# A pre-norm attention and mixture-of-experts layer on one core: constant products taken out of the first step, one product moved in every step, and the last step's opening put in another order

## The chip, the core and the metric

The kernel runs on one NeuronCore of a Trainium2 chip. The metric is the device time of one execution in microseconds (us), the median of several runs. Each engine (PE for matrix products, DVE, ACT, POOL, and SP, which here only issues DMA transfers) has a program of its own, works through it in order, and waits for the others on semaphores.

## What is computed

One transformer layer over 16 sequences of 256 tokens with 128 channels, in float32. The attention has 16 heads of 8 channels, is causal, and turns queries and keys by an angle that depends on the head. The feed-forward part computes all 6 experts for every token and weighs the two best.

```python
x = x + attention(layernorm(x), W_attn, b_attn, W_proj, b_proj)   # softmax(q k^T / sqrt(8)) v, causal
h = layernorm(x)
w, idx = top_k(h @ Wg + bg, 2); w = softmax(w)                    # two of six experts per token
y = gelu(h @ W1[e] + b1[e]) @ W2[e] + b2[e]                       # every expert e
x = x + sum_e combine(w, idx)[e] * y[e]
```

## The kernel before

**Steps.** The sequences are taken in pairs, 512 tokens each, in eight steps, 0 to 7. Step p does the attention of pair p, the feed-forward part of pair p-1, and the projections of pair p+1. Step 0 has no feed-forward part, and step 7 (`more` is False) prepares no further pair. Behind step 7 stands the feed-forward part of pair 7 alone. The order of the work on each engine is written out by hand: `step` of each engine for steps 1 to 7, and a list of its own for step 0 at the end of the program of PE.

**Units of the attention.** A pair has 20 score units (`score`, 10 for each of its two sequences; each fills a PSUM bank with q k products of small tiles, lines 1152 and 1158), 10 value units (`value`, line 1176), and 6 units of row maxima for each sequence (`maxima`, lines 1117 and 1124, reduced by DVE in line 815). ACT takes the exponential of each score unit (`exp`, line 629). POOL adds the exponentials up over the keys (`add_keys`, line 537), and PE finishes these sums in `row_sums`. `max_rows` transposes the maxima, ACT copies them to `maxT` (line 614), and SP's `shift` (line 436) writes them into `q_stack` as extra rows, so that the score products come out with the maximum already taken off. The scores 0 and 10, first of their sequence, wait for that transfer. There are two score banks, so a score unit waits for the exponential two units before it.

**Units of the feed-forward part.** `up(f, n)`, n from 0 to 11, makes half of an expert's hidden values by three products of 512 columns (line 1243), in two banks taken in turn; it waits until `gelu` (ACT, line 647) has emptied the bank, so up n waits for GELU n-2. `lower(f, e)` multiplies back (line 1258) and DVE adds the weighted result up (`weigh`, line 931). `gate_logits` (line 1214) starts the choice of the experts; DVE turns the logits into weights (`gate_top`, `gate_weights`), PE transposes these (`weight_rows`, line 1223), ACT copies them (line 657), PE multiplies them by the second bias (`base`, line 1230), and DVE adds that to the residual (`base` of DVE, line 925). Up 1 waits until DVE has read the logits, which lie in the same bank. Exponential and GELU are in different function tables of ACT, and each change between them is an instruction of its own (ACT_TABLE_LOAD).

**Around score 10.** In step p, PE does lower 1, scores 10 and 11, ups 4 and 5, the row sums of the first sequence, scores 12 and 13, and ups 6 and 7. ACT does exponentials 8 to 11, a table load, GELUs 4 to 7, another load, and exponentials 12 and 13. Up 6 waits for GELU 4.

**Step 0.** With no feed-forward part, PE's list puts `warm(n)` between the attention units: n products of constants (`fill`, 128x128 by 512 columns, line 1267), whose result nobody reads. Ten of them are `warm(2)`, from maxima unit 3 of the second sequence on; behind them stand a `warm(6)` ahead of `project(0)` and a `warm(12)` ahead of `transpose_x2(0)`. SP issues `shift(0, 0, 0)` and then `values(0, 0)`, which loads `v_diag`, the operand of the value units (line 418); value 0 waits for it.

**The last step's opening.** In all steps PE opens with `gate_logits`, values 0 to 2, scores 4 and 5, and maxima; then follow `weight_rows`, up 0, `base`, up 1, and ups 2 and 3 between maxima 3 to 5. In the same place ACT copies the weight rows, loads the GELU table, and does GELUs 0 to 3.

Of the kernel before, what the change touches and what calls it, by code (L numbers as in the profile page):

```python
# [75 lines left out]
NMAX = len(MAX_UNITS)  # L76
# [44 lines left out]
def layer_program(nc, x, w_attn, b_attn, w_proj, b_proj, wg, bg, w1, b1, w2, b2, const, out):  # L121
    with ExitStack() as ctx:
# [243 lines left out]
        def _(sp):  # L366
# [42 lines left out]
            def values(p, buf):  # L409

                sp.wait_ge(v_out, 16 * p + 16)

                sp.wait_ge(stack_in, STACK_DMA * p + STACK_DMA)
                if p < 2:
                    sp.wait_ge(v_zero, p + 1)
                reuse(sp, pv, NVP * (p - 1))
                for i in range(G):
                    sp.dma_start(v_diag[buf][KB * i:KB * i + KB, :, D * i:D * i + D, :].rearrange("s n d g -> s n (d g)"),
                                 v_dram[p % 2][:, KB * i:KB * i + KB].rearrange("(n s) c -> s n c", s=KB)).then_inc(v_in, 16)

            def front(p):

                for n in range(3):
                    for m in range(2):
                        if p < 2 and m == 0 and n > 0:
                            continue
                        write_part(sp, p, n, m)
                sp.wait_ge(v_ready, p + 1)
                sp.dma_start(v_dram[p % 2].rearrange("(t s) c -> s t c", s=P), v_tok[:, :, :]).then_inc(v_out, 16)

            def shift(p, buf, b):

                sp.wait_ge(maxT_ready, 2 * p + b + 1)
                for hf in range(2):
                    at = HALF * hf + DATA
                    sp.dma_start(q_stack[buf][at:at + 3, :, b * T:b * T + T].rearrange("n (hp i) t -> n hp i t", i=2),
                                 maxT[3 * HPH * hf:3 * HPH * hf + 3 * HPH, :, b * T:b * T + T]).then_inc(shift_in[b][hf], 16)
# [23 lines left out]
            stack(0, 0, slice(0, T), slots=slice(HS // 2, HS))  # L461
            stack(0, 0, slice(T, TOK), done=late_in)
            front(1)
            shift(0, 0, 0)
            values(0, 0)
            stack(1, 1)
            load_again(0)
            sp.wait_ge(base_zero, 2)
# [126 lines left out]
        def _(act):  # L595
# [5 lines left out]
            def front_qk(p, n):  # L601

                ready, parts, ps = ((q_ps, q_parts, up_ps[1]), (k_ps, k_parts, up_ps[0]))[n]
                if n == 0:
                    reuse(act, parts_out, PARTS_DMA * p)
                act.wait_ge(ready, p + 1)
                nc.scalar.activation(parts[:, 0, :], ps[:, :], ACT.Identity, bias=bqk[:, n:n + 1]).then_inc(qk_first, 1)
# [31 lines left out]
            def touch_gelu():  # L639

                nc.scalar.activation(act_pad[:, :], wait_act[:, :], ACT.Gelu)

            def gelu(p, n, banks=up_ps):
                act.wait_ge(hid_ps, NCH * p + n + 1)

                reuse(act, y_ps, E * p + (n - HIDS) // CH + 1 if n >= HIDS else E * (p - 1) + (n - HIDS + NCH) // CH + 1)
                nc.scalar.activation(hidden[:, n % HIDS, :], banks[n % len(banks)][:, :], ACT.Gelu, bias=b1_col[:, n:n + 1]).then_inc(gelus, 1)  # L647
# [7 lines left out]
            def weight_rows(p):  # L655
                act.wait_ge(combT_ps, p + 1)
                nc.scalar.activation(combT[:, :], down[0:BASE, :], ACT.Copy).then_inc(combT_ready, 1)
# [7 lines left out]
            def step(p, more, prev=True):  # L665
                f = p - 1
                if more:
                    front_x(p + 1)
                first_sums(p, 0)
                exp(p, 4)  # L670
                if prev:
                    gate_exp(f)
                exp(p, 5)
                if more:
                    front_qk(p + 1, 0)
                if more:
                    front_qk(p + 1, 1)
                if prev:
                    weight_rows(f)
                    touch_gelu()  # L680
                    for n in range(4):
                        gelu(f, n)
                exp(p, 6)
                exp(p, 7)
                max_rows(p, 1)
                for n in range(8, 12):
                    exp(p, n)
                if prev:
                    for n in range(4, 8):
                        gelu(f, n)  # L690
                exp(p, 12)
                exp(p, 13)
                first_sums(p, 1)
                for n in range(14, NSP):
                    exp(p, n)
                if prev:
                    gelu(f, 8)
                    gelu(f, 9)
                if more:
                    max_rows(p + 1, 0)  # L700
                if prev:
                    gelu(f, 10)
                    gelu(f, 11)
                if more:
                    exp(p + 1, 0)
                    exp(p + 1, 1)
                first_half(p)
                if more:
                    exp(p + 1, 2)
                    exp(p + 1, 3)  # L710
# [42 lines left out]
            f = PAIRS - 1  # L753
# [7 lines left out]
        def _(dve):  # L761
# [173 lines left out]
            def step(p, loads, more, prev=True, ahead=False):  # L935
                f = p - 1
                if not ahead:
                    maxima(p, 1, 0, 1)
                if prev:
                    gate_top(f)  # L940
                if not ahead:
                    maxima(p, 1, 1, 2)
                if prev:
                    gate_weights(f)
                if more:
                    front_qk(p + 1, 0)
                    front_qk(p + 1, 1)
                if more:
                    front_v(p + 1)
                maxima(p, 1, 2, 3)  # L950
                if prev:
                    base(f)
                maxima(p, 1, 3, NMAX)
                max_cut(p, 1)
                if prev:
                    weigh(f, 0)
                if prev:
                    weigh(f, 1)
                if loads:
                    front_stats(p + 2)  # L960
                outputs(p, 0)
                if loads:
                    front_norm(p + 2)
                if more:
                    maxima(p + 1, 0, 0, 1)
                if prev:
                    weigh(f, 2)
                if more:
                    maxima(p + 1, 0, 1, NMAX)
                    max_cut(p + 1, 0)  # L970
                else:
                    add_keys(p, 1)
                outputs(p, 1)
                if prev:
                    weigh(f, 3)
                residual(p)
                if more:
                    weigh(f, 4)
                layernorm_apply(xn2, x2, moments2, rstd2, x2_rstd, p).then_inc(xn2_ready, 1)
                weigh(f, 5 if more else 4)  # L980
                second_half(p)
                if not more:
                    weigh(f, 5, banks=spare_down)
# [64 lines left out]
            f = PAIRS - 1  # L1048
# [16 lines left out]
        def _(pe):  # L1065
# [200 lines left out]
                for n in range(count):  # L1266
                    mm(ps[:, :], fill[:, 0:P], fill[:, :], start=True, stop=True)  # L1267

            def step(p, buf, more, prev=True, ahead=False):
                f = p - 1  # L1270

                if more:
# [26 lines left out]
                if prev:  # L1299
                    up(f, 3)  # L1300

                score(p, buf, 6)
                score(p, buf, 7)
                maxima(p, buf, 1, 5, NMAX)
# [6 lines left out]
                value(p, buf, 4)  # L1311
                if prev:
                    lower(f, 1)
                score(p, buf, 10)
                score(p, buf, 11)
                if prev:
                    up(f, 4)
                    up(f, 5)
                row_sums(p, 0)

# [103 lines left out]
            score(0, 0, 1)  # L1424
            pe.wait_ge(bias_cols, 2)
            maxima(0, 0, 1, 3, 4, banks=two_max)
            warm(2)
            score(0, 0, 2)
            score(0, 0, 3)
            value(0, 0, 0)  # L1430
            maxima(0, 0, 1, 4, 5, banks=two_max)
            warm(2)
            score(0, 0, 4)
            score(0, 0, 5)
            value(0, 0, 1)
            maxima(0, 0, 1, 5, NMAX, banks=two_max)
            warm(2)
            score(0, 0, 6)
            value(0, 0, 2)
            score(0, 0, 7)  # L1440
            warm(2)
            max_rows(0, 1)
            value(0, 0, 3)
            score(0, 0, 8)
            score(0, 0, 9)
            maxima(1, 1, 0, 0, 1, banks=two_max)
            warm(2)
            value(0, 0, 4)
            maxima(1, 1, 0, 1, 2, banks=two_max)
            score(0, 0, 10)  # L1450
            score(0, 0, 11)
            warm(2)
            maxima(1, 1, 0, 2, 3, banks=two_max)
            row_sums(0, 0)
            score(0, 0, 12)
            score(0, 0, 13)
            warm(2)
            maxima(1, 1, 0, 3, 4, banks=two_max)
            value(0, 0, 5)
            score(0, 0, 14)  # L1460
            score(0, 0, 15)
            warm(2)
            maxima(1, 1, 0, 4, 5, banks=two_max)
            value(0, 0, 6)
            score(0, 0, 16)
            score(0, 0, 17)
            warm(2)
            maxima(1, 1, 0, 5, NMAX, banks=two_max)
            value(0, 0, 7)
            score(0, 0, 18)  # L1470
            score(0, 0, 19)
            value(0, 0, 8)
            warm(2)
            max_rows(1, 0)
            value(0, 0, 9)
            row_sums(0, 1)
# [70 lines left out]
```

## Time and profile before

| what | us |
|---|---|
| median of 3 runs | 462.01 |
| lowest and highest of them | 460.21, 464.36 |
| the profiled execution's own time | 464.41 |
| its span, first to last instruction | 462.6 |
| PE busy in the span | 422.6 (91%) |

The profile is of one execution. Its times count from the start of its span, and 1.8 us lie around the span. The mean granted clock of PE was 0.967 of full speed. It has two levels, 1.2 and 2.4 GHz, which the windows show as 0.50 and 1.00. The profile names an instruction by the line of the program and by the tiles that it writes and reads; a wait stands in brackets behind the instruction that waited, with what released it.

### The profile page before, as it was taken

Reading aid. Unit: us, or ns where it says so; the run is one execution under the profiler, and the core shown is the slowest. Engines: PE = TensorE matmul, PEld = TensorE weight load, DVE = VectorE, ACT = ScalarE, POOL = GpSimd, SP = SyncE. Lnnn points to the kernel's source line nnn. Section 1 sums busy time; section 2 is a strip of 40 time slices with the busy share of each in tenths; the row PEclk is TensorE's granted clock in tenths of the full one; section 3 lists DMA queues with packets and bytes.
Section 4 is the critical chain, followed back from the end, with each engine's and each line's share of the span. In section 5 each row is a group of like instructions: output and inputs, shape, how many; then the busy total and the mean of one; then the engine's idle time right before and its main releaser. Section 6 shows DMA issues by size and latency. Waiting matters only on the chain.

```text
span 462.6 us, 18435 instructions
## 1 busy us (share of the span) xinstructions
PE 422.6 (91%) x7720; PEld 301.5 (65%) x7720; DVE 315.1 (68%) x902; ACT 240.0 (52%) x388; POOL 175.9 (38%) x179
## 2 busy tenths in 40 slices
PE   8687887997999999999999999999999799899997
PEld 3333444575776768676767777576867577576887
DVE  5666577556788568957788668857787358646754
ACT  2212432466456674658467665457467565467251
POOL 3623752441634362533443362524354162420100
PEclk9987989799999999999999999799999999899999
DMA  6995510165025611363026602363016501000000
GB/s 206 295 277 132 129 48 5 36 191 123 4 72 135 192 26 49 92 187 93 4 72 171 169 9 67 87 185 82 10 44 168 166 15 34 20 5 3 1 23 25
DMA packets 58024, 42.22 MB, mean 91 GB/s; under 512 B 19871, under 2 KB 56254, under 8 KB 56382
## 3 DMA queue, kind: packets, MB, share of 16 engines
q1 hardware_dynamic: 57054, 40.33, 32.2%
q8 instruction: 61, 1.00, 1.0%
q10 hardware_dynamic: 896, 0.79, 0.5%
q14 instruction: 13, 0.11, 0.1%
HBM read 23.41 MB, written 17.30 MB: 88 GB/s over the span
## 4 chain that ended last, share of the span: by engine, by line
PE 59%; DVE 14%; issue 7%; DMA 6%; ACT 6%; POOL 4%; SPq 3%; ACTq 1%; DVEq 0%; POOLq 0%
PE down L1258 15%; PE up L1243 11%; PE att L1176 6%; DVE neg_max L815 5%; DMA q_stack<-maxT 4%; PE score L1158 3%; POOL p_sum L537 3%; PE max L1117 3%; PE max L1124 2%; PE score L1152 2%; PE down L1267 2%; ACT probs L629 2%; PE att L1198 2%; PE up L1083 1%; SPq L359 1%
## 5 line engine op out<-in xcount | busy, mean ns | idle before, releaser
L629 ACT ACTIVATE probs<-score 128x512 f32<-128x512 f32 (+1 forms) x160 | 82.4, 552 | 86.2 <-PE score L1158 84.0
L537 POOL TENSOR_TENSOR p_sum<-p_sum,probs 128x256 f32<-128x256 f32 (+1 forms) x90 | 86.4, 960 | 70.9 <-ACT probs L629 62.5
L815 DVE TENSOR_REDUCE neg_max<-max 128x4 f32<-128x1024 f32 (+2 forms) x85 | 88.2, 1037 | 36.7 <-PE max L1124 36.4
L1258 PE MATMUL down<-w_sb,hidden 128*128 128x128 f32 x664 | 84.7, 281 | 0.0
L1258 PEld LDWEIGHTS down<-w_sb,hidden 128*128 128x128 f32 x664 | 77.4, 191 | 5.6 <-ACT hidden L647 3.8
L647 ACT ACTIVATE hidden<-up,b_col 128x512 f32<-128x512 f32 x87 | 57.9, 687 | 44.3 <-PE up L1243 44.0
L931 DVE SCALAR_TENSOR_TENSOR acc<-down,combine,acc 128x128 f32<-128x128 f32 x164 | 46.0, 344 | 39.8 <-PE down L1258 39.7
L1176 PE MATMUL att<-probs,v_diag 128*32 128x256 f32 (+7 forms) x1024 | 58.7, 317 | 6.7 <-ACT probs L629 2.6
L537 POOL TENSOR_TENSOR p_sum<-probs 128x896 f32<-128x896 f32 x15 | 31.7, 2111 | 59.0 <-ACT probs L629 59.0
L1176 PEld LDWEIGHTS att<-probs,v_diag 128*32 128x32 f32 x1024 | 37.3, 143 | 25.2 <-issue 14.8
L1158 PE MATMUL score<-q_stack,k_stack 51*32 51x160 bf16 (+7 forms) x2048 | 48.3, 226 | 0.0
L1243 PE MATMUL up<-x_h,w_h 128*128 128x512 f32 x87 | 41.5, 478 | 3.7 <-ACT hidden L647 2.4
L503 POOL TENSOR_TENSOR var_eps<-moments,eps 128x4 f32<-128x4 f32 x16 | 3.3, 203 | 94.1 <-DVE moments L773 93.9
L853 DVE RECIPROCAL rsum<-att 128x256 f32<-128x256 f32 x16 | 28.1, 1757 | 15.3 <-PE att L1191 15.3
L1152 PE MATMUL score<-mask_k,ident_b 64*32 64x64 bf16 (+1 forms) x1280 | 30.8, 191 | 7.0 <-DMA q_stack<-maxT 6.9
L1152 PEld LDWEIGHTS score<-mask_k,ident_b 64*32 64x32 bf16 x1280 | 18.0, 91 | 28.8 <-issue 12.1
L1243 PE MATMUL up<-x_l,w_h 128*128 128x512 f32 x87 | 34.8, 399 | 0.0
L1243 PE MATMUL up<-x_h,w_l 128*128 128x512 f32 x87 | 34.7, 399 | 0.0
L1158 PEld LDWEIGHTS score<-q_stack,k_stack 51*32 51x32 bf16 x2048 | 30.9, 93 | 0.0
L1124 PE MATMUL max<-k_stack,q_stack 48*64 48x192 bf16 (+3 forms) x904 | 30.9, 233 | 0.0
L1267 PE MATMUL down<-fill 128*128 128x512 bf16 x94 | 28.6, 440 | 1.2 <-POOL eps L493 1.2
L614 ACT ACTIVATE maxT<-max 24x512 bf16<-24x512 bf16 x16 | 9.4, 587 | 34.4 <-PE max L1135 34.4
(161 smaller groups left out, 645.0 us busy)
## 6 DMA issues: line engine op xcount, KB each, us to landing
q_stack<-q_scratch SPq DMA_DIRECT2D x7, 896.0 KB, 6.6
k_stack<-k_scratch SPq DMA_DIRECT2D x7, 896.0 KB, 6.9
q_scratch<-q_parts SPq DMA_DIRECT2D x16, 192.0 KB, 2.9
k_scratch<-k_parts SPq DMA_DIRECT2D x16, 192.0 KB, 3.2
xs<-L_attn_x SPq DMA_DIRECT2D x8, 256.0 KB, 3.2
k_scratch<-k_parts SPq DMA_DIRECT2D x16, 128.0 KB, 2.5
v_scratch<-v_tok SPq DMA_DIRECT2D x8, 256.0 KB, 3.6
v_diag<-v_scratch SPq DMA_DIRECT2D x32, 64.0 KB, 2.3
```

Of the source, the lines that this page charges most:

```text
L537: pool.tensor_tensor(total, sofar, new, ALU.add).then_inc(key_sums, 1)
L629: nc.scalar.activation(probs_of(u, 1)[:, 0, :], score_ps[n % 2][:, 0:UNIT_COLS[u]], ACT.Exp, scale=SCALE).then_inc(exps, 1)
L647: nc.scalar.activation(hidden[:, n % HIDS, :], banks[n % len(banks)][:, :], ACT.Gelu, bias=b1_col[:, n:n + 1]).then_inc(gelus, 1)
L815: nc.vector.tensor_reduce(neg_max[:, b * NQ + qt, :].rearrange("p (f m) -> p f m", f=2)[:, :, hp:hp + n], ps[:, :, 0:n * keys].rearrange(" ...
L931: last = nc.vector.scalar_tensor_tensor(acc[:, t, :], banks[e % len(banks)][:, t * C:t * C + C], combine[:, t, e:e + 1], acc[:, t, :], ALU ...
L1124: last = mm(ps[QB * i:QB * i + QB, hf, m * keys:m * keys + keys], q_stack[buf][lo_row:lo_row + DATA, slot, b * T + QB * qt:b * T + QB * qt ...
L1152: mm(blocks, ident_b[half, half.start:half.start + KB], mask_k[half, 0:len(run), :], start=j == SCORE_UNITS[u][0][0], stop=False, skip_gro ...
L1158: last = mm(ps[KB * i:KB * i + KB, off:off + w], k_stack[buf][lo_row:lo_row + ROWS, slot, b * T + KB * j:b * T + KB * j + KB], q_stack[buf ...
L1176: last = mm(att[KB * g:KB * g + KB, KB * j:T], v_diag[buf][:, b * NJ + j, :, g], probs_of(u, 1)[:, 0, off:off + T - KB * j], start=(j == 0 ...
L1243: last = mm(banks[n % len(banks)][:, :], ww[:, e, c * P:c * P + P], xx[:, :], start=(m == 0), stop=(m == 2))
L1258: last = mm(ps[:, t * C:t * C + C], hidden[:, (e * CH + c) % HIDS, t * P:t * P + P], w2_sb[:, e * CH + c, :], start=(c == 0), stop=(c == C ...
L1267: mm(ps[:, :], fill[:, 0:P], fill[:, :], start=True, stop=True)
```

## The change

Three edits.

1. Step 0: PE's ten `warm(2)` are taken out (20 constant products); the `warm(6)` and the `warm(12)` stay, and so do those before the first scores. SP issues `values(0, 0)` ahead of `shift(0, 0, 0)`.
2. Steps 1 to 7: PE does up 4 ahead of scores 10 and 11; up 5 stays behind them.
3. Step 7: PE opens by a list of its own, `open_last`. Up 0 stands right behind the gate's logits, ups 1, 2 and 3 among values, scores and maxima, `weight_rows` and `base` far later. ACT loads the GELU table and does GELUs 0 to 2 ahead of its copy of the weight rows. DVE adds the base between maxima 3 and 4, and no longer between 2 and 3.

```diff
 # SP, step 0
             front(1)
+            values(0, 0)
             shift(0, 0, 0)
-            values(0, 0)
             stack(1, 1)
...
 # ACT, step
+                if not more:
+                    touch_gelu()
+                    for n in range(3):
+                        gelu(f, n)
                 if prev:
                     weight_rows(f)
+                if more:
                     touch_gelu()
-                    for n in range(4):
-                        gelu(f, n)
+                for n in range(0 if more else 3, 4):
+                    gelu(f, n)
...
 # DVE, step
                 maxima(p, 1, 2, 3)
-                if prev:
+                if more:
                     base(f)
-                maxima(p, 1, 3, NMAX)
+                maxima(p, 1, 3, 4)
+                if not more:
+                    base(f)
+                maxima(p, 1, 4, NMAX)
...
 # PE, step 7 opens with this
+            def open_last(p, buf):
+                f = p - 1
+                gate_logits(f)
+                up(f, 0)
+                value(p, buf, 0)
+                score(p, buf, 4)
+                maxima(p, buf, 1, 1, 2)
+                value(p, buf, 1)
+                up(f, 1)
+                score(p, buf, 5)
+                maxima(p, buf, 1, 2, 3)
+                up(f, 2)
+                value(p, buf, 2)
+                maxima(p, buf, 1, 3, 4)
+                weight_rows(f)
+                up(f, 3)
+                base(f)
+                maxima(p, buf, 1, 4, 5)
...
 # PE, step
                 if prev:
                     lower(f, 1)
+                if prev:
+                    up(f, 4)
                 score(p, buf, 10)
                 score(p, buf, 11)
                 if prev:
-                    up(f, 4)
                     up(f, 5)
                 row_sums(p, 0)
...
 # PE, step 0; ten of these go
             maxima(0, 0, 1, 3, 4, banks=two_max)
-            warm(2)
             score(0, 0, 2)
...
```

On SP, in step 0, the four transfers of the values (line 418) and the two of the shift (line 436) change places; the two behind them load the whole `q_stack` and `k_stack` of pair 1:

```order
 L429 DMA v_scratch<-v_tok 128x4x128
+L418 DMA v_diag<-v_scratch 32x16x32 x4
 L436 DMA q_stack<-maxT 3x8x256 x2
-L418 DMA v_diag<-v_scratch 32x16x32 x4
 L406 DMA q_stack<-q_scratch 112x4096
 L406 DMA k_stack<-k_scratch 112x4096
```

The shift waits for ACT's `maxT`; the values no longer stand behind that wait.

On PE, in step 1, behind lower 1 (the row of line 1258), before the change; the rows with `mask_k` and `q_stack` are scores 10 and 11, and the last three are up 4:

```order
L1258 MATMUL down<-w_sb,hidden 128x128 x8
L1152 MATMUL score<-mask_k,ident_b 32x2x32 x4
L1158 MATMUL score<-q_stack,k_stack 32x256 x8
L1152 MATMUL score<-mask_k,ident_b 32x2x32 x4
L1158 MATMUL score<-q_stack,k_stack 32x256 x8
L1243 MATMUL up<-x_h,w_h 128x512
L1243 MATMUL up<-x_l,w_h 128x512
L1243 MATMUL up<-x_h,w_l 128x512
```

The same place after the change, where each line has a number 8 higher:

```order
L1266 MATMUL down<-w_sb,hidden 128x128 x8
L1251 MATMUL up<-x_h,w_h 128x512
L1251 MATMUL up<-x_l,w_h 128x512
L1251 MATMUL up<-x_h,w_l 128x512
L1160 MATMUL score<-mask_k,ident_b 32x2x32 x4
L1166 MATMUL score<-q_stack,k_stack 32x256 x8
L1160 MATMUL score<-mask_k,ident_b 32x2x32 x4
L1166 MATMUL score<-q_stack,k_stack 32x256 x8
```

The three products of up 4 have moved from behind the two scores to ahead of them.

On ACT, in step 7, from exponential 5 (line 629) to exponentials 6 and 7 (the last row); line 657 is the copy of the weight rows, line 647 the GELUs:

```order
 L629 ACTIVATE probs<-score 128x512
-L657 ACTIVATE combT<-down 70x512
 L641 ACT_TABLE_LOAD
 L641 ACTIVATE act_pad<-wait_act 1x1
-L647 ACTIVATE hidden<-up,b_col 128x512 x4
+L647 ACTIVATE hidden<-up,b_col 128x512 x3
+L657 ACTIVATE combT<-down 70x512
+L647 ACTIVATE hidden<-up,b_col 128x512
 L629 ACT_TABLE_LOAD
 L629 ACTIVATE probs<-score 128x512 x2
```

The table load and three GELUs now stand ahead of the copy, right behind exponential 5.

## Rows read from the trace of the kernel before

**Rows 1.** The page: chain that ended last, share of the span

```profile
PE 59%; DVE 14%; issue 7%; DMA 6%; ACT 6%; POOL 4%; SPq 3%; ACTq 1%; DVEq 0%; POOLq 0%
```

**Rows 2.** Timeline of SP, first step: start, duration, line, count

```profile
32.01 0.59 SPq L429 DMA_DIRECT2D v_scratch<-v_tok  x1
35.80 1.69 SPq L436 DMA_DIRECT2D q_stack<-maxT  x2
37.60 3.20 SPq L418 DMA_DIRECT2D v_diag<-v_scratch  x4
```

**Rows 3.** Timeline of PE, first step, value 0, wait in brackets

```profile
42.72 1.09 PE L1176 MATMUL att<-probs,v_diag 128*32 128x256 f32 x8 [1.92 <-DMA v_diag<-v_scratch]
```

**Rows 4.** Windows, all work: four of step 0, one of step 5

```profile
core 0: us, PE busy (x) PEld busy (x) DVE busy (x) ACT busy (x) POOL busy (x), PEclk, DMA share, GB/s
41.00:47.90 6.90, 5.18 (x103) 2.48 (x104) 2.69 (x2) 2.14 (x5) 2.90 (x2) 0.51 0.98 267
47.90:61.50 13.60, 10.11 (x309) 5.69 (x306) 9.63 (x23) 4.93 (x10) 9.49 (x10) 1.00 0.42 92
61.50:64.90 3.40, 3.40 (x77) 1.39 (x72) 2.27 (x6) 1.09 (x2) 1.20 (x2) 0.50 0.25 73
64.90:71.40 6.50, 5.75 (x216) 4.16 (x208) 3.93 (x6) 2.34 (x5) 4.81 (x6) 1.00 0.03 9
290.20:297.00 6.80, 6.80 (x62) 2.84 (x60) 6.14 (x25) 2.65 (x5) 3.46 (x4) 0.50 0.03 6
```

**Rows 5.** Windows, constant products (line 1267): PE busy, PEclk, DMA

```profile
41.00:47.90 6.90, 1.07 (x3) 0.51 0.98 267
47.90:61.50 13.60, 2.99 (x10) 1.00 0.42 92
61.50:64.90 3.40, 1.04 (x2) 0.50 0.25 73
64.90:71.40 6.50, 1.21 (x4) 1.00 0.03 9
```

**Rows 6.** Timeline of PE, end of step 0

```profile
71.78 1.47 PE L1267 MATMUL down<-fill 128*128 128x512 bf16 x6
73.81 1.16 PE L1198 MATMUL att<-wp,yT 128*128 128x128 f32 x8 [0.56 <-DVE yT L856]
75.70 2.76 PE L1267 MATMUL down<-fill 128*128 128x512 bf16 x12
79.61 0.66 PE L1205 MATMUL att<-cst,xn 128*128 128x128 f32 x4 [1.15 <-DVE xn L779]
```

**Rows 7.** Waits of PE at score 10, steps 1, 3, 6: total, times

```profile
PE score L1152 <- DMA q_stack<-maxT: 2.8, 1, 2.8
PE score L1152 <- DMA q_stack<-maxT: 0.6, 1, 0.6
PE score L1152 <- DMA q_stack<-maxT: 1.9, 1, 1.9
```

**Rows 8.** Timeline of PE, step 4: ups 4, 5 and 6

```profile
259.03 0.50 PE L1243 MATMUL up<-x_h,w_h 128*128 128x512 f32 x1
259.83 0.40 PE L1243 MATMUL up<-x_h,w_h 128*128 128x512 f32 x1
262.38 0.50 PE L1243 MATMUL up<-x_h,w_h 128*128 128x512 f32 x1 [0.43 <-ACT hidden L647]
```

**Rows 9.** Timeline of ACT, step 4: exponentials 10, 11, table load

```profile
259.24 1.09 ACT L629 ACTIVATE probs<-score 128x512 f32<-128x512 f32 x2 [3.17 <-PE score L1158]
260.35 1.28 ACT L647 ACT_TABLE_LOAD   x1
```

**Rows 10.** Windows, opening of step 7, columns as rows 4

```profile
392.68:406.57 13.89, 12.19 (x232) 8.39 (x233) 9.42 (x34) 6.67 (x13) 5.10 (x4) 0.88 0.08 23
399.40:402.80 3.40, 3.40 (x19) 2.33 (x21) 0.89 (x2) 2.69 (x5) 0.73 (x1) 0.50 0.04 10
```

**Rows 11.** Timeline of ACT, opening of step 7, exponential 5

```profile
396.21 0.60 ACT L629 ACTIVATE probs<-score 128x512 f32<-128x512 f32 x1 [0.44 <-PE score L1158]
```

More of the change, by code:

```diff
@@ L1267, in warm, with open_step @@
                     mm(ps[:, :], fill[:, 0:P], fill[:, :], start=True, stop=True)
-            def step(p, buf, more, prev=True, ahead=False):
+            def open_last(p, buf):
[16 more added lines that the diff above has]
+                maxima(p, buf, 1, 4, 5)
+            def open_step(p, buf, more, prev, ahead):
                 f = p - 1
@@ L1300, in step @@
                     up(f, 3)
+            def step(p, buf, more, prev=True, ahead=False):
+                f = p - 1
+                if more:
+                    open_step(p, buf, more, prev, ahead)
+                else:
+                    open_last(p, buf)
                 score(p, buf, 6)
@@ L1431, in _ @@
             maxima(0, 0, 1, 4, 5, banks=two_max)
-            warm(2)
             score(0, 0, 4)
@@ L1436, in _ @@
             maxima(0, 0, 1, 5, NMAX, banks=two_max)
-            warm(2)
             score(0, 0, 6)
@@ L1440, in _ @@
             score(0, 0, 7)
-            warm(2)
             max_rows(0, 1)
@@ L1446, in _ @@
             maxima(1, 1, 0, 0, 1, banks=two_max)
-            warm(2)
             value(0, 0, 4)
@@ L1451, in _ @@
             score(0, 0, 11)
-            warm(2)
             maxima(1, 1, 0, 2, 3, banks=two_max)
@@ L1456, in _ @@
             score(0, 0, 13)
-            warm(2)
             maxima(1, 1, 0, 3, 4, banks=two_max)
@@ L1461, in _ @@
             score(0, 0, 15)
-            warm(2)
             maxima(1, 1, 0, 4, 5, banks=two_max)
@@ L1466, in _ @@
             score(0, 0, 17)
-            warm(2)
             maxima(1, 1, 0, 5, NMAX, banks=two_max)
@@ L1472, in _ @@
             value(0, 0, 8)
-            warm(2)
             max_rows(1, 0)
```

## Prediction, before the run

> **What bounds the kernel.** I read the chain of waits first. PE holds 59% of it and DVE 14%, transfers only 6% [rows 1]. So PE sets the end, and an edit counts by what it puts on PE's path or takes from it, and by the clock at which PE runs. I then went to the three places of the change. In step 0 the reader is to see one wait of 1.92 us for the values' transfer [rows 3], and four stretches between 41.0 and 71.4 us, at half clock, full, half and full, in which PE is busy for 24.4 of 30.4 us [rows 4]. In the steps behind it PE waits for the shift at score 10 in three of seven: 2.8, 0.6 and 1.9 us in steps 1, 3 and 6 [rows 7]; in the other four it finds the transfer landed. In step 7's opening PE is busy for 12.19 of 13.89 us, 3.4 of these at half clock [rows 10].
>
> **Edit 1, step 0: what goes.** Before, SP was free at 32.01 + 0.59 = 32.60, stood still for the shift until 35.80, and issued the values from 37.60 on [rows 2]. Now the values start at 32.60; with the same 3.20 us of issue they are out at 35.80, just as the shift is released. Their last transfer is issued 5 us earlier, so value 0's wait of 1.92 goes, and the shift is not delayed (at most by 0.2, if one issue is slow). The stack loads behind them start some 3 us earlier; nobody waits for them. The 20 constant products held PE for 1.07 + 2.99 + 1.04 + 1.21 = 6.31 us [rows 5].
>
> **Edit 1: what comes back.** Without the constants PE has only attention units from 39 to 72 us. Count them by clock. At half clock they took 5.18 - 1.07 = 4.11 and 3.40 - 1.04 = 2.36, at full clock 10.11 - 2.99 = 7.12 and 5.75 - 1.21 = 4.54 [rows 4, 5]. The clock fell at 41 even with the constants there, behind waits for the shift and the values. Step 5 shows what follows such a fall where no constants are: from 290.2 to 297.0 PE was busy all the time, with values, scores, maxima and the first projections, and stayed at half clock for 6.8 us [rows 4]. I therefore take it that the clock falls near 41 again and stays down through the attention units. They then need 4.11 + 2.36 + 2 x (7.12 + 4.54) = 29.8 us, from 40.5 (the pair of constants ahead of score 2 gone) to 70.3, where before they ended at 71.4. PE alone has become the bound of step 0, and of 8 us taken out 1.1 is left.
>
> The end of step 0 decides about that 1.1. Before, project began at 73.81, released by DVE, 2.4 behind the row sums, and the six constants (1.47) fitted under this wait [rows 6]. If the clock is back with the six constants, project begins at 72.7: gain 1.1. If not, they take 2.9 and the maxima ahead of them 0.8, so project begins at 74.0 and takes 2.3 in place of 1.16: loss 1.3. Between these ends I take a gain of 0.4. The outer bounds: 7 us of gain with the clock up throughout, 3.6 of loss with it down to step 1 (both under the rivals).
>
> **Edit 2, up 4 ahead of scores 10 and 11.** One up holds PE for 259.83 - 259.03 = 0.80 [rows 8]. What hangs on score 10 is ACT: exponentials 10 and 11 start on the scores (259.24, released by PE), the table load follows at 260.35 with 1.28, then GELU 4, and up 6 starts at 262.38 after a wait of 0.43 for it [rows 8, 9]. That chain from score 10 to up 6 holds no up 4: PE's work between them was already shorter than ACT's. So where score 10 finds its transfer landed, score 10 comes 0.80 later, the whole chain with it, and PE's wait ahead of up 6 grows from 0.43 to about 1.2. Behind up 6 stand maxima, value 5, lower 2 and exponentials 12 and 13, all queued behind it or behind GELUs 4 to 7, and PE runs on with hardly a gap; nothing gives the 0.80 back. Where score 10 waits, up 4 hides in the wait, but ACT still sets up 6, so nothing is gained either. By step: 0 in steps 1 and 6 (waits of 2.8 and 1.9), 0.80 - 0.6 = 0.2 in step 3, 0.80 in steps 2, 4, 5 and 7. Sum 3.4 us of loss. The bounds are 0 (every score 10 waits longer than an up lasts) and 7 x 0.80 = 5.6 (none waits). A gain is excluded, since the chain behind score 10 keeps its length.
>
> **Edit 3, the last step's opening.** At full clock PE's work there is 12.19 - 1.70 = 10.5 us [rows 10]. It stays the same; the waits change. The new one: up 2 takes the bank of up 0 and needs GELU 0, which stands behind exponential 5 and the table load. Exponential 5 began at 396.21 upon its score [rows 11]; with ups 0 and 1 ahead of that score it begins at 396.21 + 1.6 = 397.8, ends at 398.4, the load (1.28) ends at 399.7, and an up follows its GELU's load by 262.38 - 261.63 = 0.75 [rows 8, 9]. Up 2 starts at 400.4, where PE, with a unit of maxima between, arrives near 398.2: a wait of 2.2, with values, maxima and weight rows queued behind it. Then DVE adds the base between maxima 3 and 4 and so delays maxima 4 and 5; I put that at up to 0.9 (an estimate: an add and a reduction, less PE's scores 6 and 7). Total 10.5 + 2.2 + 0.9 = 13.6 against 13.89: gain 0.3 at full clock. Before, two waits for ACT and DVE brought 3.4 us at half clock [rows 10]; a wait of 2.2 can do that again, which is 1.7 more: loss 1.4. Between these I take 0.4 of loss.
>
> A rule of the Trainium skill bears on this wait: by "ScalarE: Activation LUTs", section "What ACT_TABLE_LOAD costs", a change of table costs a drain of about 1.38 us beside the load's 1.28. By it, up 2 would wait 1.4 us longer, and edit 3 would lose 1.8. The rows show exponential 11 at an end by 260.33, the load beginning at 260.35 and up 6 running 0.75 after its end [rows 8, 9]: no such drain here, so the sum goes without it.
>
> **Sum.** -0.4 + 3.4 + 0.4 = 3.4 us of loss. The profiled execution took 464.41, 2.4 above the median of the runs shown, so 467.8 on its scale and 462.01 + 3.4 = 465.4 beside the median. One per cent, 4.6 us, is about what a measurement of this kernel can tell from no change: its three runs lie 4.2 apart. Slower by less than that is the likeliest result, chance 0.55, with 463.5 to 467.5 as its own range.
>
> **Rivals.**
> - *The clock stays up in step 0* (0.15). The constants and the long wait go, so PE works through without a gap. For it: the fall at 41 comes with the wait of 1.92 [rows 3]. Against it: step 5, busy and at half clock [rows 4]. Then the constants (6.3), the wait (1.9) and half the slow work ((4.11 + 2.36) / 2 = 3.2) go, 11.4 at most; POOL's sums and DVE's reciprocals on that path do not shrink, so I put it at 7. With the rest: 462.0 - 7 + 3.8 = 458.8. The Trainium skill's page "TensorE: Matmul & The Clock Gate", section "HAM oscillation — how this bites in real kernels", puts the fall down to gaps in which the array idles, and speaks for this rival; the step 5 row speaks against it.
> - *The clock stays down past step 0* (0.18), the slower side. Place: the twelve constants behind project. If the granted clock is still at half when they begin, they take 5.5 in place of 2.76, of which the wait of 1.15 behind them hides a part, and the transposes 1.3 in place of 0.66 [rows 6]: 1.6 + 0.7 more, on top of the 1.3 at project: 3.6 in all. Then 462.0 + 3.6 + 3.8 = 469.4, slower by over 1%. Against it: in step 0 before, the clock was up again from 64.9 on, with a pair of constants in the slow stretch [rows 4, 5].
> - *Up 4 only fills time* (0.12): the shift lands late in every step, as in steps 1 and 6 [rows 7], because the changed start shifts SP's transfers, and the move does neither what it costs nor what it is for. Then edit 2 is 0 and the time 462.0.
>
> **How the numbers follow.** Faster by over 1% (below 457.4) needs the first rival with nearer its 11.4, or with a cheaper up 4: 0.10. Slower by over 1% (above 466.6): the second rival and the upper edge of the forecast, 0.25. The rest, 0.65, is within 1%. The range runs from the first rival, 458.5, to just short of the second, 469.0.
>
> **What would show it.** In the profile after: value 0 without a wait, near 40.5; PEclk 0.50 from about 41 to 70 with PE busy nearly all the time; project near 73; in the steps where score 10 follows up 4 at once, up 6 waiting 1.2 for a GELU; in step 7 a wait of some 2 us at up 2 for a GELU. The forecast is wrong if step 0 is at full clock (the first rival), if the time from lower 1 to up 6 is no longer than before in steps 2, 4 and 5, or if lower 0 of step 7 comes clearly earlier after its gate logits than 13.9.

## The result, and the profile after

| kernel | median, us (runs) | ratio to before, 95% interval |
|---|---|---|
| before | 461.86 (20) | |
| whole change | 465.58 (20) | 1.0088 [1.0057, 1.012] |

The change costs 0.9%, 3.7 us by the medians; forecast were 3.4 and 465.4. The total came out, in part by luck, for two terms of the sum did not: edit 3 cost several times its 0.4, and edit 2 seems to cost less than its 3.4. The rest of this document is about that. One caution for all numbers below: runs of one and the same kernel lie up to 17 us apart here, and the ratio leaves out, on both sides, runs over 1.5% above the fastest of their kernel, so it and the two medians can differ by some us; where they do, both are given.

The chain that ended last has hardly changed [rows 1]: PE holds it.

```profile
PE 60%; DVE 14%; ACT 7%; issue 6%; POOL 5%; DMA 4%; SPq 2%; ACTq 1%; DVEq 0%; POOLq 0%
```

**Step 0.** On SP the values' four transfers go out at 31.89, and the shift still at 35.73 (before: 35.80 [rows 2]). On PE value 0 runs at 40.47 with no wait, where 1.92 us stood [rows 3]. The timelines, start, duration and line:

```profile
31.89 3.26 SPq L418 DMA_DIRECT2D v_diag<-v_scratch  x4
35.73 1.70 SPq L436 DMA_DIRECT2D q_stack<-maxT  x2
```

```profile
40.47 0.67 PE L1184 MATMUL att<-probs,v_diag 128*32 128x256 f32 x8
```

Windows of the whole change (columns as rows 4): two of step 0, then the opening of step 7, from the first gate product to lower 0, and its two stretches at half clock:

```profile
core 0: us, PE busy (x) PEld busy (x) DVE busy (x) ACT busy (x) POOL busy (x), PEclk, DMA share, GB/s
41.00:64.90 23.90, 21.39 (x581) 13.22 (x582) 18.23 (x34) 8.52 (x18) 16.39 (x15) 0.50 0.44 106
64.90:70.99 6.09, 4.50 (x122) 2.85 (x102) 3.82 (x5) 1.25 (x3) 2.54 (x3) 0.99 0.03 8
388.45:406.93 18.48, 15.22 (x232) 8.89 (x233) 9.10 (x34) 8.41 (x15) 5.07 (x4) 0.72 0.06 17
389.40:396.20 6.80, 6.80 (x73) 3.33 (x76) 4.27 (x30) 0.67 (x2) 1.41 (x1) 0.51 0.04 10
399.30:402.70 3.40, 3.40 (x28) 1.73 (x29) 0.08 (x1) 1.19 (x2) 1.06 (x2) 0.53 0.01 2
```

In step 0 the clock is down for 23.9 us in one piece, where before two stretches of 6.9 and 3.4 were [rows 4]. It fell at 41 again although the wait ahead of value 0 was gone and PE had been busy without a gap from 39.0 to 41.0. Yet step 0 ends earlier than in the profile of before. PE's timeline there answers to [rows 6]; project begins at 70.99 instead of 73.81, released by DVE as before:

```profile
68.98 1.47 PE L1275 MATMUL down<-fill 128*128 128x512 bf16 x6
70.99 1.16 PE L1206 MATMUL att<-wp,yT 128*128 128x128 f32 x8 [0.54 <-DVE yT L861]
72.88 2.76 PE L1275 MATMUL down<-fill 128*128 128x512 bf16 x12
76.79 0.66 PE L1213 MATMUL att<-cst,xn 128*128 128x128 f32 x4 [1.14 <-DVE xn L784]
```

**Ups 4 and 6.** PE's waits over the span: for GELUs 10.3 us in 8 waits, where before 2.4 in 7 stood; for the shift 2.4 where 6.9 in 6 stood, of which score 10 had 5.3 [rows 7].

```profile
PE up L1251 <- ACT hidden L647: 10.3, 8, 2.4
PE score L1160 <- DMA q_stack<-maxT: 2.4, 3, 1.1
```

PE's timeline in step 4: up 4, up 5 and up 6, the first product of each. Up 6 waits 1.21 where it waited 0.43 [rows 8], in steps 2 to 6 alike (1.21 or 1.22):

```profile
256.23 0.49 PE L1251 MATMUL up<-x_h,w_h 128*128 128x512 f32 x1
257.52 0.50 PE L1251 MATMUL up<-x_h,w_h 128*128 128x512 f32 x1
260.97 0.50 PE L1251 MATMUL up<-x_h,w_h 128*128 128x512 f32 x1 [1.21 <-ACT hidden L647]
```

**The last step's opening** lasts 18.48 us instead of 13.89 [rows 10]. PE's timeline: the first gate product, the first products of ups 0, 1 and 2, and the maxima in front of lower 0:

```profile
388.45 0.28 PE L1222 MATMUL up<-wg_hl,x_h 128*128 128x16 f32 x1 [1.02 <-DVE x_l L873]
389.47 0.78 PE L1251 MATMUL up<-x_h,w_h 128*128 128x512 f32 x1
394.46 0.80 PE L1251 MATMUL up<-x_h,w_h 128*128 128x512 f32 x1
399.29 0.64 PE L1251 MATMUL up<-x_h,w_h 128*128 128x512 f32 x1 [2.44 <-ACT hidden L647]
406.57 0.30 PE L1125 MATMUL max<-mask_q,ident_b 64*64 64x256 bf16 x4 [0.82 <-DVE neg_max L820]
```

ACT's timeline there, exponential 5 [rows 11], the table load and GELUs 0 and 1:

```profile
396.56 0.60 ACT L629 ACTIVATE probs<-score 128x512 f32<-128x512 f32 x1 [3.09 <-PE score L1166]
397.17 1.28 ACT L641 ACT_TABLE_LOAD   x1
398.57 1.23 ACT L647 ACTIVATE hidden<-up,b_col 128x512 f32<-128x512 f32 x2
```

The reader is to see three things. Up 2 waits 2.44 for GELU 0, as forecast (2.2). Ups 0 and 1 run at half clock (0.78 and 0.80 for a product that takes 0.48 to 0.50 at full), so the clock had fallen right behind the gate products, at 389.4, while the wait of up 2 begins at 399.29 - 2.44 = 396.85. And exponential 5 waits 3.09 us for its score: all that PE does slowly in front of score 5 delays GELU 0 as well.

### The profile page after: what moved, and what is told of

It is laid out like the page before. It is cut to its first block, busy times and chain, and to the rows that moved or that the text cites. A ratio compares the mean times of both kernels' runs of the same rounds, so it can differ in the third digit from the quotient of the medians.

```text
span 464.4 us, 18395 instructions
## 1 busy us (share of the span) xinstructions
PE 423.6 (91%) x7700; PEld 301.2 (65%) x7700; DVE 318.7 (69%) x902; ACT 239.4 (52%) x388; POOL 176.2 (38%) x179
## 4 chain that ended last, share of the span: by engine, by line
PE 60%; DVE 14%; ACT 7%; issue 6%; POOL 5%; DMA 4%; SPq 2%; ACTq 1%; DVEq 0%; POOLq 0%
PE down L1266 15%; PE up L1251 12%; PE att L1184 7%; DVE neg_max L820 4%; POOL p_sum L537 4%; PE score L1166 3%; PE max L1125 3%; PE max L1132 3%; PE score L1160 2%; ACT probs L629 2%; PE att L1206 2%; DVE acc L936 2%; ACT L647 2%; DMA q_stack<-maxT 2%; SPq L359 1%
## 5 line engine op out<-in xcount | busy, mean ns | idle before, releaser
L1184 PE MATMUL att<-probs,v_diag 128*32 128x256 f32 (+7 forms) x1024 | 62.0, 327 | 4.3 <-ACT probs L629 1.9
L1184 PEld LDWEIGHTS att<-probs,v_diag 128*32 128x32 f32 x1024 | 38.3, 145 | 26.3 <-issue 16.2
L1251 PE MATMUL up<-x_h,w_h 128*128 128x512 f32 x87 | 42.6, 489 | 11.5 <-ACT hidden L647 10.3
L1251 PEld LDWEIGHTS up<-x_h,w_h 128*128 128x128 f32 x87 | 16.6, 191 | 18.9 <-ACT hidden L647 11.7
```

Of the source, the lines that this page charges most:

```text
L1184: last = mm(att[KB * g:KB * g + KB, KB * j:T], v_diag[buf][:, b * NJ + j, :, g], probs_of(u, 1)[:, 0, off:off + T - KB * j], start=(j == 0 ...
L1251: last = mm(banks[n % len(banks)][:, :], ww[:, e, c * P:c * P + P], xx[:, :], start=(m == 0), stop=(m == 2))
```

## The experiments

"Before" is the kernel before, run beside the others on the same chip; "clock" is the mean granted clock over the runs of a kernel, a number that every run reports.

| kernel | median, us (runs) | before | ratio, 95% interval | clock (before) |
|---|---|---|---|---|
| edit 1 alone | 461.74 (6) | 460.96 | none given | 0.961 (0.971) |
| edit 2 alone | 461.41 (12) | 460.96 | 1.0039 [0.9999, 1.0079] | 0.975 (0.971) |
| edit 3 alone | 465.79 (12) | 460.96 | 1.0086 [1.004, 1.0133] | 0.965 (0.971) |
| ups 4 and 5 ahead | 468.65 (6) | 460.96 | 1.016 [1.0092, 1.0227] | 0.972 (0.971) |
| edits 1 and 2 | 462.69 (12) | 462.06 | 0.9919 [0.986, 0.9977] | 0.960 (0.968) |
| values early only | 462.58 (12) | 462.06 | 0.9965 [0.9911, 1.0019] | 0.970 (0.968) |
| edit 3, waits filled | 462.36 (12) | 462.06 | 1.0092 [1.0035, 1.0149] | 0.972 (0.968) |
| edit 3, up 2 later | 465.33 (6) | 462.06 | 1.0114 [1.0039, 1.0189] | 0.966 (0.968) |
| constants out only | 462.74 (12) | 461.11 | 1.0021 [0.9965, 1.0076] | 0.956 (0.972) |
| edit 3, one wait filled | 464.77 (12) | 461.11 | 1.0085 [1.0042, 1.0127] | 0.967 (0.972) |
| whole change, waits filled | 461.56 (12) | 461.11 | 1.001 [0.9974, 1.0047] | 0.965 (0.972) |
| before, gate waits filled | 455.72 (6) | 461.11 | 0.9846 [0.9787, 0.9904] | 0.983 (0.972) |

**Which edit.** First the edits one by one, and edit 2 in a double dose.

Edit 1 alone is the first part of the diff (SP, step 0) and the last (PE, step 0).

> Edit 1 alone (no pairs of constants in step 0, values issued ahead of the shift). Theory: PE at half clock becomes the bound of step 0, and what the constants and the wait gave back is mostly lost to the clock. Project begins 0 to 4 us earlier than the kernel before's 73.8, PEclk is 0.50 over most of 41 to 65 us, and the time is 0.5 to 3 us lower. Rival (clock up throughout): project near 67, time about 7 us lower.

Measured: 461.74, 0.8 above before, with six runs and no interval. Project began at 70.64. No gain that can be seen, and no loss.

Edit 2 alone, the diff's part on `step` of PE:

> Edit 2 alone (up 4 ahead of scores 10 and 11). Theory: ACT's chain from score 10 to GELU 4 keeps its length and starts an up later wherever the shift has landed, so up 6 waits 1.2 us for GELU 4 where it waited 0.4, lower 1 to up 6 takes 6.5 in place of 5.8, and the time is 2 to 3.5 us higher, as four to six of the seven steps lose 0.7. Rival (up 4 only fills a wait): no change, or up to 2 us lower.

Measured: 1.8 us by the ratio (0 to 3.6), 0.45 by the medians. The mechanism is the forecast one: up 6 waits 1.21 in steps 2 to 4, and a step without a clock loss lasts 51.1 instead of 50.4 from gate to gate. Doubled:

```diff
                     lower(f, 1)
+                    up(f, 4)
+                    up(f, 5)
                 score(p, buf, 10)
                 score(p, buf, 11)
-                    up(f, 4)
-                    up(f, 5)
```

> Ups 4 and 5 both ahead of scores 10 and 11, nothing else changed. Theory: the loss of edit 2 doubles, since score 10 comes two ups later: lower 1 to up 6 takes 7.2 to 7.3 us where the shift has landed, up 6 waits about 1.9 us, and the time is 5 to 8 us higher. Rival (ups ahead of score 10 fill a wait): no more than edit 2 alone.

Measured: 468.65, 1.6% or 7.4 us more, which is more than the double of edit 2's 1.8. Up 6 waits 1.54, where about 1.9 was expected. PE's timeline, up 6 of step 4:

```profile
261.35 0.50 PE L1243 MATMUL up<-x_h,w_h 128*128 128x512 f32 x1 [1.54 <-ACT hidden L647]
```

From lower 1 to up 6 it is now some 7.2 us, after 6.54 with one up ahead and 5.83 with none. Each up put ahead of score 10 lengthens the step, because ACT's chain to GELU 4 starts at that score.

Edit 3 alone (the diff's `open_last` and its parts on ACT and DVE):

> Edit 3 alone (the last step opens with ups 0 to 3 between the attention's units). Theory: up 2 waits about 2.3 us for GELU 0 behind exponential 5 and a table load; from the gate's logits to lower 0 it takes 13.5 us where the clock stays up, and 15 to 18.5 where it falls in that wait or before, against 13.9 before. The time is 0 to 4 us higher, 2 at the middle. Rival: the long opening seen after the whole change was only a fall of the clock that comes as often in the kernel before; then the time is within 1 us of before.

Measured: 465.79, as slow as the whole change. Its opening took 18.51 us at a mean clock of 0.63:

```profile
388.67:407.18 18.51, 15.48 (x232) 9.47 (x232) 9.10 (x34) 8.16 (x15) 5.08 (x4) 0.63 0.06 16
```

So edit 3 is most of the loss. The other side of it is edits 1 and 2 without edit 3, the diff without `open_last` and its parts on ACT and DVE:

> Edits 1 and 2 together, without edit 3. Theory (the costs add: edit 1 +0.8, edit 2 +1.8, nearly all the loss is edit 3's): 461.5 to 463.5, gate to lower 0 in the last step 12.5 to 14. Rival (the loss comes of edits 1 and 2 moving the phase of all that follows, edit 3 only happened to be where it shows): 464.5 to 466.5, as with all three.

Measured: 462.69 against 462.06. Here the ratio says 0.8% faster, the medians 0.1% slower: five of its twelve runs lie at 454.9 to 459.7, seven at 462.7 to 465.0. Its opening took 15.62 us, not 12.5 to 14, with the clock down for 10 us of it. Whether edits 1 and 2 gain a little together stays open; that they don't make the loss is clear either way.

**What in edit 3.** Two reasons were left: the clock in the opening, or the new wait for GELU 0. The next kernels take them apart. First, constant products in both waits of edit 3's opening; they add work and can only help by the clock.

```diff
                 f = p - 1
+                warm(4, up_ps[0])
                 gate_logits(f)
                 up(f, 0)
...
                 maxima(p, buf, 1, 2, 3)
+                pe.wait_ge(exps, NSP * p + 5)
+                warm(9, score_ps[0])
                 up(f, 2)
```

> Edit 3 alone, plus 4 constant products ahead of the gate products and 9 ahead of up 2, both in stretches in which TensorE waits (1.02 and 2.21 us). Theory (edit 3 costs by the clock: with it low, the first gate product to lower 0 took 18.51 us, at full clock the same work would take about 13): the clock stays up after the gate products, gate to lower 0 takes 12.7 to 14.5, and the time is 460 to 462.5, no more than 0.4 % above the kernel before. Rival (the order costs: GELUs 0 to 2 now stand behind exps 4 and 5, and up 2 waits for them): gate to lower 0 stays above 16 though the clock is full, and the time stays at 464.5 to 466.5.

Measured: median 462.36, 3.0 below edit 3 with up 2 later (465.33, below), which ran beside it without the products; gate to lower 0 14.14 us. By the medians that is the theory's 0.1% above before, by the ratio 0.9%, so this run alone doesn't settle it. The whole change with the same products is clearer:

> The whole change, plus in the last step's opening 4 constant products ahead of the gate products and 9 ahead of up 2. Theory (the change loses by edit 3 with a low clock in that opening; the products took edit 3 alone from 465.8 to 462.4): gate to lower 0 at most 14.5 instead of 18.48, 461.5 to 463.5, some 3 below the whole change and 0 to 1.5 above the kernel before. Rival (in the whole change the loss is spread over the three edits): 464.5 to 466.

Measured: 461.56, ratio 1.001. With 13 products more, 4.0 us less than the whole change (the kernel before took 461.11 and 461.86 beside them): the loss is made up. That the clock is all of the loss does not follow, since such products help the kernel before as well (the last experiment below); the same 13 in its last step alone were not run. The opening, 14.13 us at full clock; then PE's timeline: the products ahead of the gate, up 1, the products ahead of up 2, up 2, and the maxima:

```profile
388.67:402.80 14.13, 12.77 (x240) 8.12 (x241) 10.58 (x34) 8.41 (x15) 5.09 (x4) 1.00 0.08 23
```

```profile
387.81 0.81 PE L1275 MATMUL up<-fill 128*128 128x512 bf16 x3 [0.16 <-issue]
392.48 0.50 PE L1251 MATMUL up<-x_h,w_h 128*128 128x512 f32 x1
394.33 1.89 PE L1275 MATMUL score<-fill 128*128 128x512 bf16 x8 [0.16 <-issue]
396.61 0.50 PE L1251 MATMUL up<-x_h,w_h 128*128 128x512 f32 x1 [0.39 <-ACT hidden L647]
402.44 0.30 PE L1125 MATMUL max<-mask_q,ident_b 64*64 64x256 bf16 x4 [0.82 <-DVE neg_max L820]
```

The wait for GELU 0 is still there, only filled: 1.89 of products and 0.39 of rest. The wait for DVE ahead of the last maxima is the same 0.82. (Some records of constant products are missing: 3 and 8 of 4 and 9.)

Only the wait ahead of the gate products filled, by the first part of that diff:

> Edit 3 alone with 4 constant products ahead of the gate products, none ahead of up 2. Theory (the clock falls in the first stretch behind the gate products, because TensorE waits 1.02 us ahead of them and they are small): with the wait filled the first stretch (gate products to up 2) runs at full clock, up 2 still waits 1.5 to 2.5 and the clock may fall there for one stretch; gate to lower 0 13.5 to 15.5, time 462 to 464. Rival (the wait of up 2 is what makes the clock fall): 465 to 466.5, gate to lower 0 above 16.

Measured: 464.77, gate to lower 0 16.56. The windows up to up 2 and behind it:

```profile
386.43:394.37 7.94, 5.50 (x99) 3.49 (x99) 7.15 (x31) 3.76 (x9) 4.01 (x3) 0.95 0.12 35
394.37:400.40 6.03, 6.03 (x37) 3.95 (x38) 1.60 (x2) 2.07 (x4) 1.07 (x2) 0.50 0.02 4
```

Here the rival's numbers came, nearly: the first stretch stays up, then the clock falls in up 2's wait, which is 2.44 again, and 6 us run at half. So the wait of up 2 does matter, as one of the places at which the clock falls. (With both waits filled it fell at a third, behind the 0.82 ahead of the last maxima: 402.50 to 406.50 at 0.59.) The opposite experiment moves work into that wait:

```diff
-                up(f, 2)
                 value(p, buf, 2)
                 maxima(p, buf, 1, 3, 4)
+                up(f, 2)
                 weight_rows(f)
```

> Edit 3 alone, with up 2 put behind value 2 and max unit 3, so that these 1.7 us of work lie in its wait of 2.21. Rival of before (the wait is what edit 3 costs): up 2 waits under 0.6, gate to lower 0 falls from 18.5 by 1.5 to 2, and the time falls from 465.8 to 463.5 to 464.5. Theory (the clock costs): the time goes with the clock of the opening, 464 to 466 where it is low over 10 us, 460 to 462 where it stays up, and up 2's wait has little to do with it.

Measured: 465.33, no gain beside edit 3 alone. Its profiled execution is the fastest of its six, 460.37, and there up 2 waits for no GELU, the clock falls only once (400.5 to 404.5), and gate to lower 0 is 14.32. But the wait has only changed its place. Maxima 3, now ahead of up 2, wait for DVE:

```profile
395.45 0.25 PE L1125 MATMUL max<-mask_q,ident_b 64*64 64x128 bf16 x4 [2.03 <-DVE neg_max L820]
```

So this run does not take the wait away, and it cannot part the wait from the clock. It does show that a wait of 2 us need not bring the clock down: from 393.40 to 397.00 it was granted in full.

For comparison the opening of the old form, without the change's edit 3, at full clock (edit 2 alone) and with 10.2 us at half clock (values early only):

```profile
389.20:401.95 12.75, 10.91 (x233) 7.32 (x233) 9.42 (x34) 6.55 (x13) 5.08 (x4) 1.00 0.09 25
```

```profile
388.70:404.29 15.59, 14.65 (x232) 9.21 (x232) 10.59 (x34) 6.54 (x13) 5.08 (x4) 0.67 0.07 20
```

At full clock the new order costs 14.13 - 12.75 = 1.4 us; with the clock down for 10.2 us it costs 18.48 - 15.59 = 2.9. Behind it `max_rows` waits 0.66 to 0.90 for DVE in four of the six profiles with edit 3 (before: not at all), because the maxima come late; in the other two the clock fell there.

So the opening is not the whole cost. The next windows hold all of step 7, from its first gate product to that of the part behind it. The first two are the whole change with its waits filled and edit 2 alone, both at full clock. The last two are the whole change and edits 1 and 2 without edit 3, both with some 10 us at half clock:

```profile
388.67:436.35 47.68, 43.13 (x781) 32.28 (x783) 31.01 (x86) 24.65 (x41) 9.04 (x9) 1.00 0.03 9
389.20:434.79 45.59, 41.21 (x773) 31.48 (x774) 28.70 (x86) 24.77 (x41) 9.05 (x9) 1.00 0.03 9
388.45:440.49 52.04, 45.64 (x773) 33.04 (x773) 29.52 (x86) 24.65 (x41) 9.02 (x9) 0.90 0.03 8
388.05:436.50 48.45, 45.01 (x774) 33.51 (x774) 29.87 (x86) 24.81 (x41) 9.05 (x9) 0.89 0.03 8
```

At equal clock the new order costs 47.68 - 45.59 = 2.1 us when the clock is up, and 52.04 - 48.45 = 3.6 when it is down. Each number is from one execution, but they say that the order alone makes about half of edit 3's 4.0 or more. The clock is not all of it.

**Edit 1 in halves.** Values early, the constants kept, which is the diff's part on SP alone:

> Half of edit 1: the values are read before the shift, the 20 constant products stay. Theory (the products fill waits and hold the clock; value 0's wait of 1.92 goes, but what comes late next is POOL's p_sum and VectorE's yT, which end the step): project of pair 0 at 71 to 73.5, time 460 to 462. Rival (value 0's wait was worth its 1.92 us): project about 1.9 earlier than in the same form with the values late, time 458.5 to 459.5.

Measured: 462.58, project at 71.77. And the constants out, values late, which is the diff's part on PE's step 0 alone, all ten `warm(2)`:

> The other half of edit 1: the 20 constant products go, the values stay behind the shift. Theory (the products hold the clock, yet step 0 ends by what POOL and VectorE send, so the clock counts for little there): the clock stays low over 10 to 24 us between 40 and 65 us, the mean granted clock of the runs falls from 0.970 to 0.955 to 0.960, project of pair 0 at 71 to 73, time 461 to 463.5. Rival (step 0 follows the clock at the full rate, half of the low time): 7 to 10 us more, 468 or above.

Measured: 462.74, clock 0.956. Project came later than expected, at 74.73, without a wait for DVE, since the six constants ahead of it ran at half clock (five of them recorded). PE's timeline, value 0, then the end of step 0:

```profile
42.91 1.09 PE L1176 MATMUL att<-probs,v_diag 128*32 128x256 f32 x8 [2.59 <-DMA v_diag<-v_scratch]
72.59 2.34 PE L1267 MATMUL down<-fill 128*128 128x512 bf16 x5 [0.33 <-issue]
74.73 1.12 PE L1198 MATMUL att<-wp,yT 128*128 128x128 f32 x8
```

Neither half moves the total by more than can be measured. Step 0 of the old form begins project at 70.4 to 73.8 in eight profiles (mean 71.7); the four with the whole of edit 1 at 70.5 to 71.8 (mean 71.0).

**A version that beats both.** The kernel before, with constant products only in waits that PE has anyway, ahead of each step's gate products:

```diff
                 if prev:
+                    warm(2 if more else 4, up_ps[1])
                     gate_logits(f)
```

> The kernel before with 2 constant products ahead of the gate products of each step and 4 in the last, in waits of 0.35 to 1.02 us that are there anyway; a candidate to beat both. Theory (the steps' openings are where the clock falls at random, and these products hold it): mean granted clock of the runs up from 0.970 to 0.975 to 0.980, time down by 1 to 3 us, 459 to 461. Rival (what TensorE does behind the gate products decides): clock as before, time 461 to 463.

Measured: 455.72, 1.5% below before (0.96 to 2.1%), six runs; more than either theory gave. The mean clock is 0.983. In the profile no opening from step 2 on has the clock down; the last one:

```profile
386.70:399.46 12.76, 10.92 (x233) 7.33 (x233) 9.39 (x34) 6.56 (x13) 5.09 (x4) 1.00 0.08 24
```

## Why the prediction was right in its total and wrong in two terms

The total, 3.4 against a measured 3.7, fits in part by luck. By the ratios edit 3 cost 3.6 us more than its term and edit 2 1.6 less, and what the edits cost alone adds up to more than the whole change costs.

- **Edit 1, -0.4: within the noise, its mechanism mostly right.** Value 0 lost its wait, the shift was not delayed, and the clock was down through most of the attention units, as forecast; the rival with the clock up in step 0 fell. It came back at 64.9, not at 70.3, and project began at 70.99, not near 73. PE did not become the only bound of step 0 either, as project still waited 0.54 for DVE. Against the mean of the eight old profiles that is 0.7 earlier, near the 0.4 I took; alone the edit measured +0.8, with no interval. The rival with the clock down past step 0 did not occur in the whole change; its first part did with only the constants out.
- **Edit 2, +3.4: mechanism right, size probably too large.** Up 6 waits 1.2 as forecast, the profiled steps are 0.7 longer, and a second up costs again. The time is +1.8 (0 to 3.6) by the ratio, +0.45 by the medians. One thing on the other side is seen: the mean clock of these runs is 0.975, before's 0.971. A straight line through the runs of before (last section) gives 3.3 us for 0.01 of clock. By it the higher clock hides 1.3 us (an estimate), which brings the medians' 0.45 to the ratio's 1.8. The other 1.6 of the 3.4 stay open.
- **Edit 3, +0.4: the step that failed.** It measured +4.0 (1.8 to 6.1) by the ratio, +4.8 by the medians. The waits were priced rightly: 2.44 and 0.82 where I had 2.2 and 0.9, and 14.13 at full clock where I had 13.6. Wrong was, first, what this was set against: 13.6 against 13.89 gave "gain 0.3", but the 13.89 held 3.4 us at half clock, and the old opening at full clock lasts 12.75. Like with like would have been a loss of 0.9 at full clock, and 1.4 was measured. Second, I let the clock fall only in up 2's wait ("1.7 more"). It fell also right behind the gate products, and slow work in front of score 5 delays GELU 0 too: 18.48, against 15.3 by my low case. Third, the maxima that come late make `max_rows` wait 0.66; I had stopped the sum at lower 0. Over the whole of step 7 the order costs 2.1 at full clock and 3.6 with the clock down. The rest goes with a lower mean clock, 0.965 against 0.971, by the same line 2.0 us (an estimate). That the new order makes the clock fall more often is not shown.
- **Up 4 only fills time:** fell, by the 1.21 in five steps. Score 10 in fact finds its transfer landed more often than before.

On the table load, "ScalarE: Activation LUTs", section "What ACT_TABLE_LOAD costs" of the Trainium skill, would put a drain of about 1.38 us beside the load. The new place shows none: exponential 5 ends by 397.16, the load begins at 397.17, and up 2's wait is 2.44, not 3.8. On the clock, the Trainium skill's page "TensorE: Matmul & The Clock Gate", section "HAM oscillation — how this bites in real kernels", puts the fall down to idle gaps of the array. The runs agree in so far as filling the gaps kept the clock up (14.13 at 1.00); yet it stays down through stretches without a gap (6.80 busy of 6.80 from 389.40 on), and with up 2 later it stayed up through a wait of 2.03.

## What to carry over

Before two orders of a stretch are compared, bring both to the same granted clock; a window that holds half-clock time flatters whatever is set against it at full clock. A reordering that leaves the amount of work alone can still open a wait, and on PE such a wait can be paid twice, as idle time and as slow work behind it (in the whole change 2.44 us, then 3.4 at half clock), which then delays the engines that feed it. An experiment that is to take a wait away tells nothing before the trace shows that the wait is gone and has not moved to another engine. Constant products earned their place in waits that were there anyway, ahead of the gate products: two in each step and four in the last gained 1.5%, while twenty in step 0, among work that waits for POOL and DVE too, could be taken out without a measurable loss.

## What the runs showed that was not expected

The scatter between runs of one kernel goes with the clock. Of the 81 runs of the kernel before beside these experiments, the 21 with a mean granted clock of at most 0.963 had a median of 465.0 us, the 13 with at least 0.978 one of 457.5. It matters where the clock is lost: with the constants out of step 0 the mean clock was 0.016 lower, for which the line of 3.3 us for 0.01 would give 5 us (an estimate), and the medians differ by 1.6. The clock falls in other steps each time (290 to 297 and 399 to 403 us in the profile of before; 184 to 188 and 389 to 400 with the values early), though the instructions there are the same. What makes one step's opening lose it and the next not, in the same order of work, was not settled.
